# A fused recurrent and expert layer on 8 cores: the prefix stage reordered, a slot map made by matmuls, expert casts and loads moved

## What was changed

1. Prefix order: what each engine does beside each prefix unit is written out in tables of its own. The value weights are transposed between the k and the v matmuls of a unit, ScalarE evicts in an explicit order, VectorE normalises the first eight tiles (before: four), and GpSimd makes all negated masks but the first two.
2. Slot map: the 16 indirect stores, the zeroing and the read back are gone. VectorE builds one-hot tiles and row numbers in four operations, TensorE multiplies them (32 matmuls of 128 x 24), VectorE copies the result as the map.
3. Casts spread: expert 6 is cast to the scratch among the masks of the prefix, expert 5 at prefix unit 24.
4. The last two channel blocks run side by side, four groups of positions each, and keep the scan's last column in a tile of its own.
5. Late loads: expert 6 is loaded after own unit 28 by SyncE, experts 5 and 7 by ScalarE's queue; three loads of residual rows wait for the first gathers of the output stage.

`order` turns each line of text into a list of (kind, number); `ex`/`ew` are evictions of row and weight tiles, `norm`, `bn`, `nb`, `tern`, `abs`, `f` the operations that the old tables had.

```diff
-WNEG = "VV" + "GV" * 7 + "G" * 16
+WNEG = "VV" + "G" * 30
...
-BU = [(c, g) for c in range(8) for g in range(4)]
-
-
-A_T = {u: [] for u in range(33)}
-A_T[0] = [("x", t) for t in range(4)] + [("w", 0), ("w", 1)]
-A_T[1] = [("w", 2), ("w", 3)]
-A_T[2] = [("x", t) for t in range(4, 8)]
-for _c in range(2, 8):
-    A_T[2 * _c - 1] += [("w", 2 * _c), ("w", 2 * _c + 1)]
-for _t in range(8, 16):
-    A_T[_t + 1] += [("x", _t)]
-for _t in range(16, 28):
-    A_T[_t + 2] += [("x", _t)]
-A_T[30] += [("x", 28), ("x", 29)]
-A_T[31] += [("x", 30), ("x", 31), ("w", WPOS["r", 0])]
-A_T[32] += [("w", WPOS["r", 1])]
+
+BU = [(c, g) for c in range(6) for g in range(4)] + [(c, g) for g in range(4) for c in (6, 7)]
...
+A_T = order({
+    0: "x0 x1 w0 x2 x3 w1",
+    1: "w2",
+    2: "x4 x5 x6 w4 x7",
+    10: "w11",
+    15: "x10",
+    16: "x12 x13",
+    17: "x15 x16",
+    32: "x31 w17",
+})
...
+A_TV = order({
+    1: "w3",
+    2: "w5",
+    3: "w6",
+    4: "w7",
+    5: "w8",
+    6: "w9",
...
+B_T[8].append(("map", 0))
...
-NORM = "VVVV" + "A" * 28
+NORM = "V" * 8 + "A" * 24
...
+DVE_K = order({
+    0: "bn0 bn1 norm0 norm1 bn2 tern0 bn3 norm2 norm3 tern1 bn4 tern2 bn5",
+    1: "norm4",
+    2: "norm6 tern4 norm7 bn8 tern5 bn9",
+    3: "bn10",
...
+ACT_A = order({
+    0: "rstd0 rstd1 abs0 ex0 ex1 rstd2 abs1 ew0 rstd3 abs2 ex2 abs3 ex3 ew1",
+    1: "f0 f1 ew2",
+    2: "abs4 ew3 rstd4 abs5 ex4 ex5 ex6 abs6 ew4 ex7 abs7",
+    3: "ew5 f2",
...
+        place = at("place", [128, 16, 128], BF16, 68 * KB)
+        idcol = at("idcol", [128, 2, 16, 24], BF16, 77 * KB)
...
-            load_w(10)
-            load_w(11)
-            sync.wait_ge(ci_in, 16)
-            sync.dma_start(map_h[:, 0:1].rearrange("(p i) o -> p (i o)", p=128), izero).then_inc(map_zero, 16)
-            for n in range(12, 16):
+            for n in range(10, 16):
                 load_w(n)
             for t in range(16, 20):
                 load_x(t)
-            for n in range(16, 20):
-                load_w(n)
+            load_w(16)
+            load_w(17)
             for t in range(20, 24):
                 load_x(t)
-            for t in range(16, 20):
+            for t in range(16, 24):
                 store_xn(t)
-            for t in range(24, 28):
-                load_x(t)
-            for t in range(20, 24):
-                store_xn(t)
-            for t in range(28, 32):
-                load_x(t)
+                load_x(t + 8)
+            load_w(18)
+            load_w(19)
             for t in range(24, 32):
                 store_xn(t)
             for n in range(20, NW):
                 load_w(n)
-            sync.wait_ge(r_mm, 32)
-            for e in (6, 5, 7):
-                if e == 5:
-                    sync.wait_ge(y_done, 32)
-                sync.wait_ge(ex_cast[e - 5], 16 * 8)
-                sync.dma_start(arena8[:, e * 16384:(e + 1) * 16384].bitcast(BF16), escr_h[e - 5]).then_inc(ex_in[e], 16)
+
+            sync.wait_ge(r_mm, 28)
+            sync.wait_ge(ex_cast[1], 16 * 8)
+            sync.dma_start(arena8[:, 6 * 16384:7 * 16384].bitcast(BF16), escr_h[1]).then_inc(ex_in[6], 16)
...
+            sync.wait_ge(hg_in[3], 16)
             for t in range(7, 10):
                 load_res(t)
...
-            for n in range(2, 16, 2):
+            for n in range(2, 8):
+                neg(n)
+            precast_expert(6)
+            for n in range(8, 16):
                 neg(n)
             gpsimd.wait_ge(v_mm, 16)
             cast_expert(0)
             for c in range(3):
                 neg(WPOS["r", c])
+            gpsimd.wait_ge(v_mm, 24)
+            precast_expert(5)
             gpsimd.wait_ge(v_mm, 32)
             cast_expert(1)
             neg(WPOS["r", 3])
+            normed(gpsimd, 31)
             cast_expert(3)
             neg(WPOS["r", 4])
-            precast_expert(6)
-            gpsimd.wait_ge(slot_done, 1)
-            gpsimd.wait_ge(ci_in, 16)
-            gpsimd.wait_ge(map_zero, 16)
-            for t in range(16):
-                gpsimd.indirect_dma_start(
-                    out=map_h[:, :], out_offset=bass.IndirectOffsetOnAxis(ap=saddr[:, t:t + 1], axis=0),
-                    in_=tokid[:, t:t + 1], in_offset=None).then_inc(map_ids, 16)
             neg(WPOS["o", 0])
             neg(WPOS["r", 5])
-            gpsimd.wait_ge(map_ids, 16 * 16)
-            gpsimd.dma_start(smap[:], map_h[:, 0:1].rearrange("(p i) o -> p (i o)", p=128)).then_inc(map_in, 16)
+            freed(gpsimd, ("map", 0))
             gpsimd.wait_ge(te_done, 1)
-            gpsimd.wait_ge(slot_done, 2)
+            gpsimd.wait_ge(slot_done, 1)
             cast_expert(4)
             neg(WPOS["o", 1])
             neg(WPOS["o", 2])
-            precast_expert(5)
             neg(WPOS["r", 6])
             neg(WPOS["o", 3])
             neg(WPOS["o", 4])
@@ -500,7 +578,6 @@
             neg(WPOS["r", 7])
             for j in (5, 6, 7):
                 neg(WPOS["o", j])
-            gpsimd.wait_ge(map_in, 16)
...
                 if n >= 1:
                     vector.wait_ge(scan_done, n)
+                if c >= 6 and n >= 26:
+                    vector.wait_ge(last_done, n - 25)
                 if n >= 2:
                     vector.wait_ge(y_done, n - 1)
...
-                init = carry[:, c:c + 1] if g == 0 else kg[(u - 1) % 2][:, 511:512]
+                if g == 0:
+                    init = carry[:, c:c + 1]
+                elif c < 6:
+                    init = kg[(u - 1) % 2][:, 511:512]
+                else:
+                    init = lastc[:, c - 6:c - 5]
                 vector.tensor_tensor_scan(kgb[:], adec[:, c:c + 1].broadcast_to([128, 512]), kgb[:], init,
                                           ALU.mult, ALU.add).then_inc(scan_done, 1)
                 vector.wait_ge(scan_done, n + 1)
+                if c >= 6 and g < 3:
+                    vector.tensor_copy(lastc[:, c - 6:c - 5], kgb[:, 511:512]).then_inc(last_done, 1)
                 vector.wait_ge(th_done, n + 1)
...
-                vector.tensor_scalar(sfl[2], sfl[1], MAGIC, float(1 - 128 * NT), ALU.subtract,
-                                     ALU.mult).then_inc(rank_dve, 1)
+                vector.tensor_scalar(sfl[2], sfl[1], MAGIC, None, ALU.subtract).then_inc(rank_dve, 1)
                 vector.wait_ge(rank_dve, 11)
-                vector.scalar_tensor_tensor(saddr[:], rts[:, 96:112], float(NT), sfl[2], ALU.mult,
-                                            ALU.add).then_inc(slot_done, 1)
+                vector.scalar_tensor_tensor(rts[:, 112:128], sfl[2], -128.0, rts[:, 96:112], ALU.mult,
+                                            ALU.add).then_inc(place_dve, 1)
                 vector.tensor_copy(slot[:], rts[:, 96:112]).then_inc(slot_done, 1)
+
+
+                ids = [idcol[:, j, :, :] for j in range(2)]
+                vector.tensor_tensor(ids[0], sfl[2].unsqueeze(2).broadcast_to([128, 16, 24]),
+                                     io24.unsqueeze(1).broadcast_to([128, 16, 24]),
+                                     ALU.is_equal).then_inc(place_dve, 1)
+                vector.wait_ge(place_dve, 1)
+                vector.tensor_tensor(place[:], rts[:, 112:128].unsqueeze(2).broadcast_to([128, 16, 128]),
+                                     iota[:, 0:128].unsqueeze(1).broadcast_to([128, 16, 128]),
+                                     ALU.is_equal).then_inc(place_dve, 1)
+                vector.wait_ge(place_dve, 2)
+                vector.scalar_tensor_tensor(ids[1], ids[0], 128.0,
+                                            io24[:, 0:16].unsqueeze(2).broadcast_to([128, 16, 24]),
+                                            ALU.mult, ALU.mult).then_inc(place_dve, 1)
+                vector.wait_ge(place_dve, 4)
+                vector.tensor_scalar(ids[0], ids[0], part, None, ALU.mult).then_inc(place_dve, 1)
...
+            def slot_map():
+                key = ("map", 0)
+                full(vector, key)
+                vector.tensor_copy(smap[:], tbank(key)[:, 0:NT]).then_inc(free_sem(key), 1)
...
+                if n == 10:
+                    slot_map()
...
+            def late_expert(e):
+                scalar.wait_ge(ex_cast[e - 5], 16 * 8)
+                scalar.dma_start(arena8[:, e * 16384:(e + 1) * 16384].bitcast(BF16),
+                                 escr_h[e - 5]).then_inc(ex_in[e], 16)
+
+            scalar.wait_ge(y_done, 32)
+            late_expert(5)
             for i in range(NT):
                 if i + 1 < NT:
                     if i >= 1:
                         scalar.wait_ge(e_mm, 2 * i)
                     evict(("s", i + 1))
+                if i == 0:
+                    late_expert(7)
...
+            def slot_ids():
+                key = ("map", 0)
+                tensor.wait_ge(place_dve, 5)
+                claim(key)
+                for t in range(16):
+                    for j in range(2):
```

(165 more changed lines are left out.)

33 lines of the change are left out of this document (1 added, 32 removed).

## The computation

```python
xn = layernorm(x)                                   # x: (4, 4096, 1024)
r = sigmoid(xn @ ternary(Wr).T); k = xn @ ternary(Wk).T; v = xn @ ternary(Wv).T
# ternary(W) = clip(round(W / s), -1, 1) * s, s = mean |row of W|
scale = exp(pos * log(sigmoid(decay)))
state = cumsum(k * v / clip(scale, 1e-10), axis=1) * scale   # along all 4096 positions
s = rmsnorm(r * state, ln_w) @ ternary(Wo).T
chosen = argmax(xn @ gate_w.T)                      # 1 of 8 experts for each row
h = xn + xn @ expert_w[chosen].T
out = x + s * silu(h)
```

## Baseline

| | value |
|---|---|
| time, median of 3 | 579.21 us (578.38 to 580.68) |
| profiled execution | 583.15 us, span of the slowest core (core 1) 581.6 us |
| spans of the 8 cores | 563.4 to 581.6 us |
| TensorE matmul busy | 490.5 us (84%) |
| VectorE busy | 329.7 us (57%) |
| ScalarE busy | 255.1 us (44%) |
| GpSimd busy | 194.5 us (33%) |
| DMA | 94.94 MB, mean 163 GB/s |
| share of the chain that ended last | TensorE 59%, DMA 10%, VectorE 10%, issue 7%, ScalarE 7%, another core or an unknown queue 3% |

### Profiler output for the unedited kernel

One profiled execution on the slowest core, in us unless ns is written; L12 is line 12 of the kernel. 1 busy time (PEld: TensorE's weight loads), 2 busy tenths in 40 slices (PEclk: granted clock), 3 DMA queues, 4 the chain that ended last, 5 costly groups with the idle time before them and its releaser, 6 DMA issues.

```text
span 581.6 us, 9460 instructions; the slowest of 8 cores (563.4 to 581.6 us)
## 1 busy us (share of the span) xinstructions
PE 490.5 (84%) x2873; PEld 241.5 (42%) x2873; DVE 329.7 (57%) x483; ACT 255.1 (44%) x379; POOL 194.5 (33%) x172
## 2 busy tenths in 40 slices
PE   0477866799596999994769799999987999989996
PEld 0333423454243555442324344444443555434442
DVE  5856986466526555782666568766531233216776
ACT  3775565646255851220335546442223544564200
POOL 0142533011022244658893836024011222023440
PEclk9987989799787999998789899999998999989999
DMA  7998226409633269893399780019693446887985
GB/s 217 340 314 245 74 77 214 144 1 184 197 120 134 74 145 183 150 115 45 54 190 139 131 176 2 2 21 190 167 373 127 123 143 140 233 268 209 366 318 186
DMA packets 33808, 94.94 MB, mean 163 GB/s; under 512 B 5008, under 2 KB 5152, under 8 KB 33376
## 3 DMA queue, kind: packets, MB, share of 16 engines
q1 hardware_dynamic: 20880, 67.31, 35.4%
q0 software_dynamic: 12880, 27.03, 26.9%
HBM read 92.47 MB, written 24.92 MB: 202 GB/s over the span
## 4 chain that ended last, share of the span: by engine, by line
PE 59%; DMA 10%; DVE 10%; issue 7%; ACT 7%; another core or an unknown queue 3%; SPq 1%; POOL 1%; DVEq 1%; ACTq 0%; POOLq 0%
PE ps L965 33%; PE ps L1051 12%; PE ps L1081 9%; PE ps L960 5%; DMA xst<-xmain 3%; DMA wst<-wr 3%; DMA hsrows<-hb 2%; ACT xnt L791 2%; DVE q L565 2%; DMA xst<-xpre 2%; DVE bnr L551 1%; DVE bnr L552 1%; DVE tnv L339 1%; ACT xg L834 1%
## 5 line engine op out<-in xcount | busy, mean ns | idle before, releaser
L965 PE MATMUL ps<-xg,wk 128*128 128x512 bf16 x512 | 137.0, 416 | 9.0 <-ACT wv L834 7.0
L965 PE MATMUL ps<-xg,wv 128*128 128x512 bf16 x512 | 124.2, 386 | 0.0
L1051 PE MATMUL ps<-arena,xsT 128*128 x368 | 84.7, 384 | 6.6 <-ACT xsT L834 6.3
L965 PEld LDWEIGHTS ps<-xg,wk 128*128 128x128 bf16 x512 | 51.4, 105 | 69.0 <-issue 26.9
L965 PEld LDWEIGHTS ps<-xg,wv 128*128 128x128 bf16 x512 | 51.4, 100 | 65.4 <-issue 9.0
L884 ACT ACTIVATE th<-ps,hwr 128x512 f32<-128x512 f32 x32 | 21.9, 685 | 117.4 <-PE ps L965 90.9
L752 DVE TENSOR_TENSOR z<-ps,xs 128x1024 f32<-128x1024 f32 x23 | 28.2, 1225 | 70.3 <-PE ps L1051 70.3
L965 PE MATMUL ps<-xg,wr 128*128 128x512 bf16 x256 | 60.5, 379 | 0.0
L1081 PE MATMUL ps<-woT,yall 128*128 128x512 bf16 x256 | 59.0, 393 | 0.0
L460 POOL DMA_INDIRECT xs<-xnrows,smap x23 | 23.0, 1002 | 104.2 <-DVE z L752 78.7
L960 PE MATMUL ps<-cbs,xnt 128*128 128x128 bf16 x256 | 21.7, 238 | 40.9 <-DVE xnt L707 19.2
(11 more groups left out here) (112 smaller groups left out, 622.2 us busy)
## 6 DMA issues: line engine op xcount, KB each, us to landing
arena<-ewt POOLq DMA_DIRECT2D x40, 256.0 KB, 10.9
xst<-xpre SPq DMA_DIRECT2D x16, 512.0 KB, 12.3
xst<-xmain SPq DMA_DIRECT2D x16, 512.0 KB, 6.3
xres<-xmain SPq DMA_DIRECT2D x16, 512.0 KB, 6.8
out<-ot SPq DMA_DIRECT2D x15, 512.0 KB
escr<-ewt POOLq DMA_DIRECT2D x24, 256.0 KB, 12.4
arena<-escr SPq DMA_DIRECT2D x3, 2048.0 KB, 15.0
hsrows<-hb SPq DMA_DIRECT2D x23, 256.0 KB, 2.3
```

The source lines that it names most:

```text
L965: inst = tensor.matmul(bank(b), wkvr[m, c][:, kc, :], xg[g][:, kc, :], start=(kc == 0), stop=(kc == NCH - 1))
L1051: inst = tensor.matmul(bank(PAIR[i % 3][nh]), xsT[i % 2][:, kc, :], rows, start=(kc == 0), stop=(kc == NCH - 1))
```

## A guess before measuring

TensorE was taken to bound the kernel where it is fed, so the change could win only the holes where it is not: 14 - 4 + 10 + 12 + 8 = 40 us, giving 539 us, between 519 and 560.

## Timing with the edit

Run time went down by 7.8%.

The kernel after takes 535.68 us (median of 4, 533.4 to 535.78), beside 579.94 us for the kernel before on the same chip: ratio 0.9225, interval 0.9184 to 0.9265. The profiled execution took 535.78 us; its slowest core (core 2) has a span of 534.2 us. In some executions one die runs at a lower granted clock and the kernel takes some per cent longer; times and ratios leave these slow executions out.

The account below looks back on a forecast made before the run.

Parts of the forecast that it names:

- Step 1: Slot map: making it on chip removes ScalarE's 20.19 us standstill during 16 small stores; 14 us back, about 4 us paid.
- Step 2: r weights: two waits of 9.33 and 8.63 us behind casts of experts 5 and 4; earlier cast gives 10 us back.
- Step 3: First store of expert results, 14.51 us behind 2 MB loads in one queue: one early, two in another queue, 12 us.
- Step 4: Prefix, 140 to 160 us: finer order closes part of the holes, against two more casts and GpSimd's masks; 8 us net.
- The rival: Holes set by DMA traffic: casts brought forward delay prefix rows and weights, about 585 us; chance of slower 0.04.

## Review

### Why the prediction was right in the time and wrong in most of its terms

The forecast was 539 us, 40 us won; measured were 535.68 us, 44 won, ratio 0.9225 (0.9184 to 0.9265). The main cause of the outcome is the new layout of the prefix stage, that is the tables of what each engine does beside a unit, the order of the loads of own rows, and the masks made by GpSimd: with that alone put back the kernel took 565.55 us (ratio 0.9752), and the first own unit's tanh came at 213.6 us instead of 182.5, with each later stage within 1 us of after. So 30.5 of the 44.9 us (the ratio's 0.0775 of 579.2) are its work. The sum was near by luck: this term was far too small, and the three others together were put at 32 us, where putting back the slot map and the casts together gave back 12.9 us and the late loads 6.0. (With the prefix that makes 49.4 us, 4.5 more than the whole, no more than the intervals of 3 to 4 us to either side of each allow.)

**Step 1, the slot map: 14 us back, 4 us paid. This step failed.** It took one standstill, ScalarE idle for 20.19 us while 16 small indirect stores ran on the slowest core, for the price of the stores. With only the stores put back the kernel took 539.63 us (ratio 0.9294, interval 0.9217 to 0.9371), 4.0 us more and not told apart from after, and the own units took 182.2 us against 183.0. From 220 to 240 us, while most of the stores ran, TensorE was busy for at least 9.95 of 10 us on all eight cores. ScalarE stood still on three of them, for 5.1 to 7.5 us, and on two of these TensorE didn't pause before 250 us. With the stores and the two casts put back together the time was 551.01 us (ratio 0.9447), 9.4 us more than with the casts alone, and the own units took 194.8 us, 6.9 more than with the casts alone (187.9). That is near the 10 us of the step, but by another path: on the slowest core, which shows no such standstill, the stores keep GpSimd until 241 us, so the next mask and the refill of the r weights come late. So the price of the stores depends on what else the stage has to wait for, and the step had no term for it. The step also read one core of eight: in that execution the standstill of ScalarE is on cores 0, 1 and 3 alone, with own units of 196.0 us in the mean, and the other five, without it, took 191.4: some 5 us, not 14. The 4 us for the new operations are about their busy time (4.4 us on VectorE, 1.0 on TensorE), not their price: behind the map's matmuls TensorE waited for VectorE for 1.51 us, which makes 2.5 us with the matmuls.

**Step 2, the r weights: 10 us back, since expert 5 is cast earlier and GpSimd is free sooner. The mechanism was right, the size too large.** Moving the casts alone won 4.9 us in the own units (187.9 against 183.0 us) and cost 2.1 us in the prefix (180.4 against 182.5); in the time it was 3.4 us, not told apart from nothing. One of the two waits for a weight load left the chain, the other stayed, with 8.91 us. Steps 1 and 2 were added, 20 us together, as if each were by itself. They meet in the same queue and the same refill: both put back gave back 12.9 us, and from before to after the own units became 9.7 us shorter.

**Step 3, the late loads: 12 us back, by taking the 2 MB loads away from in front of the first store of expert results. The wait was the right one; its size was twice too large, and its cause only in part the queue.** With the three expert loads in front of the stores again, in the same queue, the expert tiles took 102.1 instead of 92.5 us, 9.6 us; in the time it was 6.0 us. The forecast took 12 of the 14.51 us that the chain puts on the store. In the kernel before TensorE had tiles in hand and was itself idle there for 5.4 us (core 1, 410 to 450 us):

```profile
PE ps L1051 <- ACT xsT L834: 5.4, 1, 5.4
```

After, the first store lands 13.9 us after its issue, and 20.9 us with the late loads put back. The Trainium skill's page "DMA: Bandwidth & Descriptors", section "Queues, rings and completion order", states that each DMA engine takes turns between the queues that have work. Here that didn't carry the store past the loads of another queue: the last load, issued 4.2 us before it, landed at 386.8 us and the store at 386.6. The same page's section "Issuing engines are not separate DMA queues" expects of another issuing engine only the time to issue; by that rule the gain would belong to the earlier load of expert 6. The trace agrees for the larger part: with one queue for all the store lands 1.1 to 1.6 us behind the last load, with two about together with it, while the landing as a whole is 7 us earlier. No run has the queue alone put back. Part of the gain was given back later: the output stage is 1.4 us longer in the median (69.4 us), and 5.5 us longer than that median of before on the core that sets the end (73.5 us), whose chain has a store of the output of 15.83 us.

**Step 4, the prefix: 8 us net. Right in direction, a fourth of the size. This step failed too.** The forecast priced one hole, 140 to 160 us, and took off for the added casts and masks. But pauses lay all through the stage, and the masks on GpSimd were no cost. Three parts of the new layout were put back one by one, and the first own tanh came later by 18.7 us with the old tables of the compute engines, by 7.9 us with loads in blocks behind stores, and by 5.4 us with the masks of the seven v weights back on VectorE; in the time 15.4, 7.5 and 2.5 us, the last not told apart from nothing. The tables act through readiness: TensorE's waits for evicted weights fell from 14.2 to 2.7 us on one core. The new tables transpose the v block between the k and the v matmuls, and ScalarE evicts weights in an order written out; which of these counts was not tried. The blocks of loads act through queue order: the load of row tile 24 was issued at 118.09 us behind four stores, and at 110.06 tile by tile. With the blocks VectorE waited 8.01 us for that tile and TensorE 4.93 us for VectorE. Pauses closed paid a second time: from 100 to 140 us the clock granted to TensorE was 0.91 of its upper level (2.4 GHz) with the tables of before and 1.00 after, and a matmul of 512 columns took 0.245 us and 0.234 us of busy time.

**The rival**, that casts brought forward starve the prefix so that the time becomes 585 us, has its mechanism but not its size: the casts cost the prefix 2.1 us. What could have been read: before, undisturbed prefix units follow each other every 3.9 us, which is 32 x 3.9 = 125 us for all, while on core 6 there were 167 us between VectorE's work on the first unit (34 us) and on the last (201 us). The difference, 42 us, is an estimate of the most that an order can win. After, the same stretch on core 6 took 144.5 us. One hole of it was priced.

What stays open: how ScalarE comes to stand still, which of the changes in the tables counts most, and why the expert tiles took 95.6 us with the stores put back and 97.2 us with stores and casts put back, against 92.5. The side by side order of the last two channel blocks had no term in the forecast and was not put back alone. With slot map and casts put back and that order kept, the own units took 194.8 us against 192.7 before, so a gain by it inside that stage is not seen.

### What to carry to other kernels

When a stage runs in program order on several engines, price a new order by the distance between the stage's length and its steady pace, not by the one hole that the chain shows; pauses spread over a stage are worth more, and they lower the granted clock as well. A standstill on one core beside a suspected cause is not that cause's price: look at the cores that don't have it, and at whether TensorE pauses there. Two changes that relieve the same queue are not worth the sum of their prices. A wait on the chain is priced by the idle time of the engine that sets the pace, not by its own length. Where transfers seem to wait for a queue, compare their landings with those of the loads around them before the queue is blamed. Don't put a group of stores that wait for results ahead of loads that could go now in one queue: here it cost 7.5 us.

### What the runs showed of the hardware

- ScalarE stood still for 5 to 20 us, with nothing in the profile that would hold it, in the own units of 8 of 24 cores (three kernels by eight cores) where the 16 indirect stores ran: 3 cores before, 3 with the stores put back, 2 with stores and casts put back. In the 56 profiled cores of the seven kernels without the stores there is none. How the stores do it is not shown. With only the stores put back TensorE didn't pause during it on two of the three cores.
- A mask of 128x1024 on GpSimd took 3.71 us at its shortest, 4.71 at its longest in the prefix, and 4.32 us in the median for its seven k blocks there in the kernel after; with the v masks back on VectorE that median was 3.71. VectorE makes the same mask in 0.75 us at its shortest (0.94 in the median of eight before). What stretches it was not isolated.
- A store of 256 KB in SyncE's queue, issued 4.2 us after the second of two 2 MB loads in ScalarE's queue, landed 13.9 us after its issue, 0.2 us ahead of that load. Behind three such loads in its own queue it took 20.9 us and landed 1.2 us after the last.
- A comparison of 128x2048 with both inputs broadcast took VectorE 2.28 us, one of 128x384 0.55 us.
